# Two turns to a loop body, and a second tile by columns on ScalarE in odd turns of layer 1

### What is the reference?

```python
# layer 0
msg = relu(x[src] + edge_attr)
agg = segment_sum(msg, dst, num_segments=12500)
out0 = relu(((1.0 + eps) * x + agg) @ W.T + b)
x = layernorm(x + out0)
# layer 1
z = concatenate([x[src], x[dst], e], axis=1)
m = relu(z @ W1 + b1) @ W2 + b2
x = layernorm(x + segment_sum(m, dst, num_segments=12500))
```

### Which lines change?

Every loop over the 28 turns becomes a loop over 14 pairs of turns whose body holds an even turn and then an odd one. In layer 1 ScalarE's picks become those of layer 0, groups 4 and 6, and group 4 is picked in odd turns alone: in even turns its eighth tile is still gathered, and the semaphores of the pick are only counted up. Group 6, which is picked in every turn, moves from steps 0 to 3 to steps 2 to 5. Cut to its core:

```diff
 ACT_PICKED = ({4: (0, 0, 0, 1, 1, 1, 2, 2), 6: (2, 3, 3, 3, 4, 4, 4, 5)},
-              {6: (0, 0, 1, 1, 2, 2, 3, 3)})
+              {4: (0, 0, 0, 1, 1, 1, 2, 2), 6: (2, 3, 3, 3, 4, 4, 4, 5)})
+
+ODD_ONLY = ((), (4,))
...
-        def tiles_gathered(layer, u):
-            return TILES - 1 if u in PICKED[layer] else TILES
+        def is_picked(layer, u, odd):
+            return u in PICKED[layer] and (odd == 1 or u not in ODD_ONLY[layer])
+
+        def tiles_gathered(layer, u, odd):
+            return TILES - 1 if is_picked(layer, u, odd) else TILES
...
-        def pick_columns(eng, copy, picked_here, layer, t, step):
+        def pick_columns(eng, copy, picked_here, layer, t, odd, step):
...
+                    if not is_picked(layer, u, odd):
+                        if c + 1 == len(steps):
+
+                            eng.sem_inc(picked[u], 1)
+                        continue
...
-                with eng.Fori(0, TURNS) as t:
-                    own = turn_no(eng, k, t)
-                    m = turn_no(eng, k + n_pass, t) if layer else own
-                    body(k, t, m, own)
...
+                with eng.Fori(0, TURNS // 2) as pair:
+                    for odd in range(2):
+                        t = pair * 2 + odd
+                        own = turn_no(eng, k, t)
+                        m = turn_no(eng, k + n_pass, t) if layer else own
+                        body(k, t, m, own, odd)
...
-                with pool.Fori(0, TURNS - 1) as t:
-                    for u in range(RING):
-                        gather_group(table, turn_no(pool, k, t), u, tiles_gathered(layer, u))
...
+                with pool.Fori(0, TURNS // 2 - 1) as pair:
+                    for odd in range(2):
+                        gather_turn(pair * 2 + odd, odd, RING)
+                gather_turn(TURNS - 2, 0, RING)
+                m = gather_turn(TURNS - 1, 1, RING - 1)
                 gather_group(table, m, RING - 1, LAST_TILES)
...
-            def lift_picked(m, u):
-
+            def lift_picked(layer, m, u, odd):
+                if not is_picked(layer, u, odd):
+                    pe.sem_inc(picked_up[u], 1)
+                    return
```

More of the change, by code:

```diff
@@ L1 @@
+import itertools
 from contextlib import ExitStack
@@ L49 @@
 assert all(v < u and len(steps) * CHUNK == P for picks in PICKED for u, steps in picks.items() for v in steps)
-assert set(PICKED[1]) <= set(PICKED[0]) and WIN + PICKS <= P and PICKS <= BLK and COLS >= TURNS * P
+assert set(PICKED[1]) <= set(PICKED[0]) and WIN + PICKS <= P and PICKS <= BLK and COLS >= TURNS * P and TURNS % 2 == 0
 assert HALF <= P and N < N_PAD and COLS % ZERO_COLS == 0 and TURNS < 2 ** STEPS and BATCHES <= WIN
@@ L294, in pick_columns @@
                         continue
+                    if not is_picked(layer, u, odd):
+                        if c + 1 == len(steps):
+                            eng.sem_inc(picked[u], 1)
+                        continue
                     edges_of = range(c * CHUNK, (c + 1) * CHUNK)
-                    places = [eng.alloc_register(f"place{layer}_{u}_{e}") for e in edges_of]
+                    places = [eng.alloc_register(f"place{next(reg_no)}") for _ in edges_of]
                     eng.load(places, pick_off[SLOTS[u]:SLOTS[u] + 1, bass.ds(t * P + c * CHUNK, CHUNK)])
@@ L308, in build @@
         ALL_STORED = 16 * (1 + 2 * BATCHES)
+        reg_no = itertools.count()
         start_regs = {nc.sync.engine: nc.sync.alloc_register("window_start")}
@@ L330, in each_turn @@
             with eng.Fori(0, n_pass) as k:
-                with eng.Fori(0, TURNS) as t:
-                    own = turn_no(eng, k, t)
-                    m = turn_no(eng, k + n_pass, t) if layer else own
-                    body(k, t, m, own)
[L335 to L344, removed]
+                with eng.Fori(0, TURNS // 2) as pair:
[4 more added lines that the diff above has]
+                        body(k, t, m, own, odd)
+                        last = k + 1 >= n_pass
+                        _, (before, after) = nc.values_load_multi_w_load_instructions(
+                            batches_final[:, bass.ds(t, 1), 0:2].rearrange("o t n -> o (t n)"), [eng.engine],
+                            min_val=0, max_val=BATCHES)
+                        first = eng.snap(before * last, min_val=0, max_val=BATCHES)
+                        end = eng.snap(after * last, min_val=0, max_val=BATCHES)
+                        with eng.If(end > first):
+                            with eng.Fori(first, end) as s:
+                                batch(s, s + layer * BATCHES, m)
+                            carry_wait(eng)
                 if after_pass:
@@ L423, in gather_pass, with gather_turn @@
                 table = A_dram if layer else x
-                with pool.Fori(0, TURNS - 1) as t:
-                    for u in range(RING):
-                        gather_group(table, turn_no(pool, k, t), u, tiles_gathered(layer, u))
-                m = turn_no(pool, k, TURNS - 1)
-                for u in range(RING - 1):
-                    gather_group(table, m, u, tiles_gathered(layer, u))
+                def gather_turn(t, odd, groups):
+                    m = turn_no(pool, k, t)
+                    for u in range(groups):
+                        gather_group(table, m, u, tiles_gathered(layer, u, odd))
+                    return m
+                with pool.Fori(0, TURNS // 2 - 1) as pair:
[3 more added lines that the diff above has]
+                m = gather_turn(TURNS - 1, 1, RING - 1)
                 gather_group(table, m, RING - 1, LAST_TILES)
@@ L501, in copy_column, with turn0 @@
                 return act.activation(out, col, ACT.Copy)
-            def turn0(k, t, m, own):
+            def turn0(k, t, m, own, odd):
                 for u in range(RING):
                     relu(m, u)
-                    pick_columns(act, copy_column, ACT_PICKED, 0, t, u)
+                    pick_columns(act, copy_column, ACT_PICKED, 0, t, odd, u)
             def batch0(s, c, m):
@@ L546, in make_hotT, with turn1 @@
                                ).then_inc(hotT_made[u], 1)
-            def turn1(k, t, m, own):
+            def turn1(k, t, m, own, odd):
                 make_hotT(t, own, 0)
@@ L553, in turn1 @@
                     relu(m, u)
-                    pick_columns(act, copy_column, ACT_PICKED, 1, t, u)
+                    pick_columns(act, copy_column, ACT_PICKED, 1, t, odd, u)
             def window_on(k):
@@ L612, in project, with lift_attr @@
                 mm.then_inc(proj_done, 1)
-            def lift_attr(m, u):
+            def lift_attr(m, u, odd):
                 pe.wait_ge(attr_in[u], m * 16)
@@ L618, in lift_attr @@
                 pe.wait_ge(added[v], c)
-                gathered_cols = tiles_gathered(0, u) * D
+                gathered_cols = tiles_gathered(0, u, odd) * D
                 mm = pe.matmul(z_ps[u % 2][:, 0:gathered_cols], ident[:], attr[:, u, 0:gathered_cols],
                                start=True, stop=True)
-                if u in PICKED[0]:
+                if is_picked(0, u, odd):
                     mm = pe.matmul(z_ps[u % 2][:, gathered_cols:], ident[:], attr[:, u, gathered_cols:],
@@ L631, in lift_picked, with turn0 @@
                           start=False, stop=True).then_inc(picked_up[u], 1)
-            def turn0(k, t, m, own):
-                lift_attr(m, 0)
+            def turn0(k, t, m, own, odd):
+                lift_attr(m, 0, odd)
                 for u in range(RING):
                     if u + 1 < RING:
-                        lift_attr(m, u + 1)
+                        lift_attr(m, u + 1, odd)
                     segment_sums(m, u, D)
                     if u + 1 in PICKED[0]:
-                        lift_picked(m, u + 1)
+                        lift_picked(0, m, u + 1, odd)
             def batch0(s, c, m):
@@ L666, in _, with spread_B @@
             pe.wait_ge(edge_row_in, 16 * RING)
-            def spread_B(m, own, u):
+            def spread_B(m, own, u, odd):
                 pe.wait_ge(hotT_made[u], own)
@@ L677, in spread_B, with turn1 @@
                     mm = pe.matmul(z_ps[u % 2][:, j * D:(j + 1) * D], hotT[:, u % 2, j, :], B_win[:, u, :],
-                                   start=True, stop=j < tiles_gathered(1, u))
+                                   start=True, stop=j < tiles_gathered(1, u, odd))
                 mm.then_inc(B_spread[u], 1)
-            def turn1(k, t, m, own):
+            def turn1(k, t, m, own, odd):
                 for u in range(RING):
-                    spread_B(m, own, u)
+                    spread_B(m, own, u, odd)
                     if u >= 1:
@@ L686, in turn1 @@
                     if u in PICKED[1]:
-                        lift_picked(m, u)
+                        lift_picked(1, m, u, odd)
                 segment_sums(m, RING - 1, D + 1)
@@ L787, in windows_of @@
             def windows_of(layer, t):
```

(16 more changed lines are left out.)

### What did one profiled run look like?

The page is one execution under the profiler, slowest core; times in us unless marked ns, Lnnn a source line. Parts: engine busy times, 40 slices in busy tenths (PEclk is TensorE's granted clock), DMA queues, the critical chain, the costliest instruction groups (busy, mean ns, idle before and its releaser), DMA issues.

```text
span 3734.1 us, 73045 instructions
## 1 busy us (share of the span) xinstructions
PE 2303.0 (62%) x11195; PEld 1934.3 (52%) x11196; DVE 1844.5 (49%) x16430; ACT 1917.1 (51%) x11752; POOL 2768.3 (74%) x2940
## 2 busy tenths in 40 slices
PE   3655556566655565566566667666766766676566
PEld 2443444444444444444465656665766656665565
DVE  5454545454555545455444444554545445454454
ACT  4454545464555546455454544644645555464554
POOL 7777777777777777777477777777777777777775
PEclk8666666666566656666655655655555666565566
DMA  5222222222222222222132323322323323232332
GB/s 119 66 62 62 61 66 63 61 64 66 63 62 63 65 63 62 63 66 64 45 76 68 77 73 73 82 68 75 80 73 78 77 73 78 73 82 69 77 78 56
DMA packets 237479, 260.61 MB, mean 70 GB/s; under 512 B 134364, under 2 KB 145596, under 8 KB 236960
## 3 DMA queue, kind: packets, MB, share of 16 engines
q0 software_dynamic: 93824, 96.26, 13.6%
q1 hardware_dynamic: 129400, 135.75, 12.5%
q10 hardware_dynamic: 13800, 24.83, 2.2%
HBM read 243.66 MB, written 12.93 MB: 69 GB/s over the span
## 4 chain that ended last, share of the span: by engine, by line
POOL 65%; issue 24%; DVE 4%; PE 3%; DVEq 2%; ACT 1%; POOLq 1%; DMA 0%; ACTq 0%; SPq 0%
POOL gat L417 65%; DVE turned L304 2%; PE sum_ps L597 1%; DVEq L297 1%; PE z_ps L677 1%; DVEq L302 1%; PE z_ps L610 1%; POOLq L314 0%; PE wide_ps L651 0%; DVEq L336 0%; DVE gat L842 0%; DVE x_b L833 0%; PE z_ps L620 0%; PE z_ps L630 0%; DVE hot L780 0%
## 5 line engine op out<-in xcount | busy, mean ns | idle before, releaser
L417 POOL DMA_INDIRECT gat<-A_dram,idx x1480 | 1396.5, 944 | 486.2 <-issue 486.2
L417 POOL DMA_INDIRECT gat<-in_x,idx x1452 | 1370.8, 944 | 448.1 <-issue 442.3
L597 PE MATMUL sum_ps<-hot,msg 128*64 128x96 f32 (+1 forms) x6272 | 1028.0, 351 | 591.3 <-ACT msg L486 584.1
L304 DVE COPY turned<-nodes 64x1 f32 x14336 | 972.5, 149 | 711.7 <-issue 706.7
L597 PEld LDWEIGHTS sum_ps<-hot,msg 128*64 128x64 f32 (+1 forms) x6272 | 933.1, 216 | 684.7 <-ACT msg L486 673.3
L501 ACT ACTIVATE turned<-nodes 64x1 f32 x10752 | 1058.5, 186 | 341.6 <-issue 339.0
L677 PE MATMUL z_ps<-B_win,attr 97*128 97x64 f32 x3136 | 649.7, 396 | 425.2 <-ACT attr L545 425.1
L677 PEld LDWEIGHTS z_ps<-B_win,attr 97*128 97x128 f32 x3136 | 619.1, 304 | 463.4 <-ACT attr L545 252.6
L486 ACT ACTIVATE msg<-gat 128x512 f32<-128x512 f32 x392 | 246.2, 628 | 728.0 <-DVE gat L845 535.6
L780 DVE TENSOR_TENSOR hot<-dst_rel,wide_ps 128x768 f32<-128x768 f32 x392 | 367.3, 943 | 297.4 <-issue 297.4
L842 DVE TENSOR_TENSOR gat<-z_ps,gat 128x512 f32<-128x512 f32 x392 | 256.0, 653 | 511.7 <-PE z_ps L630 170.0
(11 more groups left out here) (84 smaller groups left out, 772.4 us busy)
## 6 DMA issues: line engine op xcount, KB each, us to landing
attr<-in_dst_row SPq DMA_DIRECT2D x196, 384.0 KB
attr<-in_ea SPq DMA_DIRECT2D x196, 256.0 KB
gat<-A_dram,idx POOLq DMA_INDIRECT x1480
gat<-in_x,idx POOLq DMA_INDIRECT x1452
idx<-in_src SPq DMA_DIRECT2D x395, 4.0 KB
B_win<-B_dram SPq DMA_DIRECT2D x196, 24.0 KB
x_b<-in_x ACTq DMA_DIRECT2D x15, 224.0 KB, 2.6
x_b<-x_dram ACTq DMA_DIRECT2D x15, 224.0 KB, 2.8
```

The costliest lines, as they stand in the source:

```text
L304: ins = copy(turned[:, SLOTS[u], e:e + 1], col)
L417: pool.indirect_dma_start(out=gat[:, u, j * D:(j + 1) * D], out_offset=None, in_=table[:, :], in_offset=bass.IndirectOffsetOnAxis(ap=idx[: ...
L597: mm = pe.matmul(sum_ps[u % 2][0:rows, 0:WIN], msg[:, u, j, 0:rows], hot[:, u, j, :], start=(j == 0), stop=(j == TILES - 1))
```

### What were the times without the change?

| | before |
|---|---|
| median of 3 runs | 3740.73 us (3740.36 to 3742.05) |
| profiled execution | 3735.9 us, span 3734.1 us |
| GpSimd busy | 2768.3 us (74%) |
| TensorE busy | 2303.0 us (62%) |
| ScalarE busy | 1917.1 us (51%) |
| VectorE busy | 1844.5 us (49%) |
| the chain that ended last | POOL 65%, issue 24%, DVE 4%, PE 3% |

### What did the forecast say?

GpSimd's gathers were taken to bound layer 1, the other engines close behind. 129.8 + 7.7 + 2.3 - 3 = 136.8 us a pair, 4.5 over 132.3; times 14 is 63 us, lowered to 45: 3785 us, range 3725 to 3812.

### Did it help?

Change in run time: +2.2%.

| | before | after |
|---|---|---|
| median | 3741.15 us (4 runs) | 3825.12 us (4 runs, 3821.27 to 3825.60) |
| ratio | | 1.022, 95% interval [1.0208, 1.0233] |
| profiled span | 3734.1 us | 3823.3 us |
| ScalarE busy | 1917.1 us | 2086.1 us |
| GpSimd busy | 2768.3 us | 2759.1 us |

The change made the kernel 84 us slower. The page of after: busy time, the chain that ended last, and the gathers of layer 1, which answer to the earlier trace rows.

The account below looks back on a forecast made before the run.

Parts of the forecast that it names:

- GpSimd's floor: Layer 1: gathers set the pace, 132.3 us a pair of turns; 14 fewer save 17.5 us, floor 131.0 us a pair.
- The others hardly faster: Last turns of layer 1: the other engines at their own pace take 129.8 us a pair, 2.5 us under GpSimd.
- The odd turn: Odd turns of layer 1: eight more column runs on ScalarE cost 15.5 us, half hidden, about 7.7 us longer.
- The even turn: Even turns of layer 1: tile 6 moves into later steps with three runs, about 2.3 us longer.
- The branch back: Between paired turns: no branch back saves part of VectorE's 7.21 us gap, taken as 3 us a pair.
- The discount: Layer 1 total: the summed 63 us at worst was lowered to 45 us, allowing for overlap.
- The strongest way to the other side: Layer 1: ScalarE's columns fit into VectorE waits, turn gap closes; 17.5 us off, 3723 us; chance of faster 0.27.

### Why was the prediction wrong?

The main cause of the measured 1.022 is ScalarE's column copies, which stand in line between a relu and the next one-hot: with the gather dropped but the copies left out and group 6 in its old steps, the kernel took 3723.96 us; with the odd turns as changed and only the even turns as before, 3792.86 us; with the whole change, 3825.12 us. The prediction had the way and the cause right and the size wrong, 3785 us and at most 3812: it took 3 us a pair of turns off for a saved branch, and the runs showed no such saving.

- **GpSimd's floor: right.** The prediction said that the gathers pace layer 1 at 132.3 us a pair of turns and that 14 fewer are worth 17.5 us. A pair took 132.3 us before, and with the copies left out 17 us came off, a ratio of 0.9956.
- **The others hardly faster: right.** It said that the other engines need 129.8 us a pair when they run behind, read off the last turns. So a few microseconds on them use up the 2.5 us of slack; with group 6's columns moved to the late steps and no second tile the pair took 134.1 us and the kernel was 22 us slower.
- **The odd turn: right, a little high.** It forecast 7.7 us, as half of the 15.5 us that eight more runs of columns take; from first to last relu an odd turn went from 45.64 us to 52.44 us, 6.8 us. ScalarE's waits for VectorE before the six relus behind the first fell from 13.4 us in the one turn to 6.4 us in the other, which hides 7.0 us of the 15.5.
- **The even turn: right.** It forecast 2.3 us for the move of group 6's columns into later steps; 47.87 us against 45.64 us is 2.2 us, and against an even turn of before (3611.19 to 3656.13, 44.94 us) 2.9 us.
- **The branch back: this step failed.** The prediction took off 3 us a pair "of the 7.21 us gap between turns on VectorE". From the last relu of a turn to the first of the next, the two ends of a pair took 25.48 + 13.76 = 39.24 us before (3585.71 to 3611.19 with a batch, 3656.13 to 3669.89 without). After, they took 26.50 + 13.58 = 40.08 us in one pair (2892.01 to 2918.51, and 2970.95 to 2984.53), and 38.6 to 40.3 us, in the mean 39.5, in the eight pairs with a batch behind the even turn alone. Nothing was saved, 0.3 us was added in the mean. At 14 pairs the wrong term is 46 us.
- **The discount: it had no reason.** The sum of the terms was 63 us, and I took it down to 45 "allowing for overlap", with no row for it. With the measured ends the sum is 129.8 + 7.7 + 2.3 + 0.3 = 140.1 us a pair, and the trace has 139.6: in the pace there is no overlap to allow for. Still 14 pairs at 7.3 us are 102 us, and the kernel lost 84: that something had to come off was right by luck. In the two profiled executions the loss in layer 1 is 17 us up to the first relu of turn 8 (2407.06 and 2424.18 us), 58 us in the next eight pairs and 14 us behind them: the first four pairs were slower than the gathers' pace before the change too, 134.3 us, and went to 138.6.

Why was nothing saved at the branch? Ten of the 14 even turns end with a batch (projection, norm and store of 896 nodes). There VectorE's gap did close, but it was not the last thing waited for. The start of a turn on VectorE with a batch ahead of it, before the change and then after it (start us, us, operation, idle before):

```profile
3604.45 1.82 DVE L780 TENSOR_TENSOR hot<-dst_rel,wide_ps 128x768 f32<-128x768 f32 x2 [3.98 <-issue]
3610.39 0.69 DVE L842 TENSOR_TENSOR gat<-z_ps,gat 128x512 f32<-128x512 f32 x1 [4.12 <-PE z_ps L677]
```

```profile
2908.32 1.82 DVE L801 TENSOR_TENSOR hot<-dst_rel,wide_ps 128x768 f32<-128x768 f32 x2 [0.27 <-issue]
2917.71 0.69 DVE L863 TENSOR_TENSOR gat<-z_ps,gat 128x512 f32<-128x512 f32 x1 [7.57 <-PE z_ps L698]
```

The 3.98 us in front of the one-hot became 0.27 us, and the wait for TensorE behind it grew from 4.12 to 7.57 us. TensorE waits for ScalarE's turned one-hot, and ScalarE comes to that only after its store and load of the batch and the load of its table. The gain went from one wait into the next. The chain of before already goes by ScalarE at this end (start us, us, what), so it could be read before the change:

```profile
3602.57 1.28 ACT L542
3603.86 1.16 ACT attr L542
3605.04 1.16 ACT attr L545
...
3606.68 3.69 PE z_ps L677 x16
```

Ten of the 14 odd turns end without a batch, and behind an odd turn the loop still branches back. VectorE's gap there shrank only from 7.21 to 6.00 us (in front of its one-hot at 2979.67 us). And ScalarE, which had been early there (the chain of before goes by VectorE's branch, with 3.52 us of issue at 3662.30 us), came late. These are ScalarE's table loads at an end without a batch, with the idle time before them: before the change, after it behind an odd turn, and after it behind an even turn, where the next turn follows in the same body.

```profile
3658.38 1.28 ACT L542 ACT_TABLE_LOAD   x1 [1.62 <-issue]
```

```profile
2975.92 1.28 ACT L561 ACT_TABLE_LOAD   x1 [4.34 <-issue]
...
3328.43 1.28 ACT L561 ACT_TABLE_LOAD   x1 [1.52 <-issue]
```

Before the change every turn ended with a branch back, and ScalarE's 1.62 us were hardly more than the 1.52 us that it takes without one. Behind an odd turn of the doubled body it takes 4.34 us, and the chain of after now goes by ScalarE there; then the end of an even turn without a batch:

```profile
2972.87 2.76 issue
...
2975.92 1.28 ACT L561
2977.22 1.16 ACT attr L561
2978.40 1.16 ACT attr L564
...
2980.02 3.68 PE z_ps L698 x16
...
3327.80 0.39 issue
...
3328.43 1.28 ACT L561
```

2.76 us at the branch back, 0.39 us without it. With the loops over pairs as the only change, these idle times were 3.67 to 3.99 us behind odd turns and 1.50 to 1.51 us behind even ones, so they come with the doubled body and not with the copies. The Trainium skill, in "Runtime: NRT & Kernel Launch", section "Instruction fetch mechanics", says that a taken branch whose target lies outside the two pages at hand has to fetch the target before execution goes on; the trace agrees as far as it goes, it shows the time and not the fetch.

Where a turn ends with neither a batch nor a branch back, the saving of 3 us is there: 10.63 us from last to first relu (9.67 once) in place of 13.76. But only four even turns end so (0, 2, 20 and 26). And behind the three odd turns with a batch and a turn to follow (1, 19 and 25) the end took 29.67 to 29.83 us in place of 25.48 to 27.02: over the layer the saving is about given back. With the pairs alone the kernel took 3737.14 us against 3740.61, ratio 0.9991 [0.9982, 1.0001], where the gathers set the pace anyway.

The strongest way to the other side, in which the columns fit into waits and 17.5 us come off, did not happen; with the copies left out and group 6 in its old steps it did (3723.96 us).

Not settled: how much of the odd turn's 6.8 us is the number of copies and how much their place. With group 6's columns in the late steps and no second tile a turn took 46.6 to 48.3 us once the first five were over, which puts some 4 to 6 us on the second tile, but no run spread the same copies over other steps.

### What carries over to other kernels?

A bottleneck engine that waits for nothing hides how near the next one is. Look for a stretch in which the others run on their own, as in the last turns here, where they lag behind the gathers, and compare paces before work is moved onto them: 129.8 us against 132.3 us left 2.5 us a pair for a move that cost 10. Work handed to an engine that others wait for in every step costs by its place in line, and not by its busy share: ScalarE was busy 51% of the time. And a gap that closes on one engine is a gain only if nothing else was about to end the same wait: the chain at that place says which engine ends it.

### What did the runs show of the hardware that was not expected?

- A ring of buffers hides a slower pace from the engine that feeds it. With group 6's columns in the late steps and no second tile, GpSimd made the same 961 gathers in 1200 us as before, while the kernel became 22 us slower: the loss stands at the end, 53 us after the last gather against 32 us.
- A run of columns needs a load of 16 registers, and its time disappears when ScalarE is late. A run of columns starts 0.52 us after a relu that waited for nothing (2927.80 to 2928.32), and 1.46 us after one that waited 0.60 us (2953.95 to 2955.41). In the first case the chain has the load at 2926.91 us, while ScalarE is still at a pass of the one-hot. So two steps with three runs took 8.4 and 8.1 us after the whole change (2927.80 to 2936.21, 2936.21 to 2944.33), less than the 9.1 us that one gets by adding a run of 1.94 us to a step of 7.1 us; this may be part of why the odd turn came out under its forecast.
- The cost of a loop's branch back came onto another engine when the body was doubled. At a turn's end without a batch, the doubled body took VectorE's gap from 7.21 to 6.00 us and ScalarE's idle time from 1.62 to 4.34 us; without the branch back ScalarE's was 1.52 us.
